# Gathers paced by weighted sums: GpSimd at most twelve gathers ahead instead of four tiles

**Profiler page.** How to read it: one execution, slowest core, us unless ns; L and a number is a source line. 1 busy time by engine, 2 the same in 40 slices (tenths; PEclk the granted TensorE clock), 3 DMA queues, 4 the chain that set the end, 5 groups by cost and what they waited for, 6 DMA issues and landing times. The chain is left out here.

```text
span 2915.8 us, 31873 instructions
## 1 busy us (share of the span) xinstructions
PE 1607.5 (55%) x7386; PEld 1235.9 (42%) x7386; DVE 2380.5 (82%) x8326; ACT 761.5 (26%) x1884; POOL 1961.7 (67%) x2064
## 2 busy tenths in 40 slices
PE   5946635565555545564565545654555445654555
PEld 5936623453334324352344333443344333432444
DVE  5768889999888878888888878888888878888873
ACT  4737612232122212221122212221122111221222
POOL 0000757777777777777777777777777777777774
PEclk8968855786578756775677656775678567775678
DMA  3300223333333333333333333333333333333332
GB/s 135 120 1 3 82 80 105 108 106 106 105 109 105 106 105 105 108 106 106 105 109 105 106 105 108 105 106 106 105 108 106 106 105 108 105 106 106 106 105 76
DMA packets 109528, 291.26 MB, mean 100 GB/s; under 512 B 34128, under 2 KB 41808, under 8 KB 107344
## 3 DMA queue, kind: packets, MB, share of 16 engines
q0 software_dynamic: 98304, 268.57, 32.4%
q1 hardware_dynamic: 10080, 20.97, 2.1%
q10 hardware_dynamic: 1008, 0.33, 0.0%
HBM read 288.69 MB, written 1.05 MB: 99 GB/s over the span
## 5 line engine op out<-in xcount | busy, mean ns | idle before, releaser
L278 POOL DMA_INDIRECT ring<-table,rows x2048 | 1954.1, 954 | 749.5 <-issue 587.2
L732 DVE SCALAR_TENSOR_TENSOR ps<-ring,wgt,ps 128x256 f32<-128x256 f32 x1792 | 865.2, 483 | 319.7 <-DMA ring<-table,rows 293.3
L1526 PE MATMUL ps<-ident,work 128*128 128x128 f32 x1088 | 261.1, 400 | 529.4 <-PEq L1519 529.4
L1526 PEld LDWEIGHTS ps<-ident,work 128*128 128x128 f32 x1088 | 201.7, 211 | 584.8 <-issue 584.8
L1540 PE MATMUL ps<-pts,work 128*128 128x128 f32 x2176 | 422.4, 361 | 35.7 <-PEq L1538 34.9
L1540 PEld LDWEIGHTS ps<-pts,work 128*128 128x128 f32 x2176 | 385.2, 268 | 84.2 <-issue 81.8
L1511 PE MATMUL ps<-work,qT 128*128 128x512 f32 (+3 forms) x576 | 310.7, 680 | 65.2 <-PEq L1508 65.2
L1245 ACT ACTIVATE pts<-ps 128x512 f32<-128x512 f32 (+2 forms) x320 | 168.6, 533 | 337.4 <-ACTq L1244 337.1
L1237 ACT ACTIVATE work<-ps,nmax 128x128 f32<-128x128 f32 (+15 forms) x128 | 149.4, 1167 | 323.0 <-ACTq L1235 323.0
L1503 PE MATMUL ps<-ident,work 128*128 128x128 f32 x128 | 47.4, 370 | 325.0 <-PEq L1501 324.8
L1511 PEld LDWEIGHTS ps<-work,qT 128*128 128x128 f32 x576 | 125.6, 239 | 196.6 <-issue 196.6
(11 more groups left out here) (234 smaller groups left out, 2690.9 us busy)
## 6 DMA issues: line engine op xcount, KB each, us to landing
ring<-table,rows POOLq DMA_INDIRECT x2048, 2.8
staged<-adj_in SPq DMA_DIRECT2D x16, 1024.0 KB, 4.8
xs<-x_in SPq DMA_DIRECT2D x4, 256.0 KB, 7.1
wpkq<-w_pkq SPq DMA_DIRECT2D x8, 128.0 KB
out<-xs SPq DMA_DIRECT2D x1, 832.0 KB, 4.4
keyd<-pk_keys SPq DMA_DIRECT2D x16, 32.0 KB
wo<-w_o SPq DMA_DIRECT2D x8, 64.0 KB
out<-xs SPq DMA_DIRECT2D x1, 192.0 KB, 2.1
```

Of the source, the lines that this page charges most:

```text
L278: nc.gpsimd.indirect_dma_start(ring[:, t % RING, k, :], None, table_d, bass.IndirectOffsetOnAxis(ap=rows[:, t % RING, k:k + 1], axis=0),). ...
L732: return v.scalar_tensor_tensor(out, row, w, acc_ps, ALU.mult, ALU.add)
L1526: ins = m.transpose(ps[:, 2 + (parity + b) % 2, j % 4 * P:(j % 4 + 1) * P], prob[:, t % 2, j * P:(j + 1) * P], ident[:, :])
```

**Timings so far.**

| | before |
|---|---|
| time, median of 3 | 2917.0 us |
| time of the profiled execution | 2917.75 us |
| span of the profiled execution | 2915.8 us |
| GpSimd (POOL) busy | 1961.7 us, 67%, 2064 instructions |
| VectorE (DVE) busy | 2380.5 us, 82%, 8326 instructions |
| TensorE (PE) busy | 1607.5 us, 55% |
| ScalarE (ACT) busy | 761.5 us, 26% |
| DMA queue of the gathers | 98304 packets, 268.57 MB, 32.4% of 16 engines' span |

**Computes.**

```python
# b = 1, n = 2048, DIM = 128, HEADS = 8, NUM_KEYS = 128, top-k 16 of 16 x 16
kv_scores, indices = _pk(x, Wq_pk, pk_keys)        # 16 rows and weights per query and head
ind = indices + offsets[None, None, :, None]       # each head has its own 16384 rows
k = jnp.einsum('bnhk,bnhkd->bnhd', kv_scores, keys_table[ind])
v = jnp.einsum('bnhk,bnhkd->bnhd', kv_scores, values_table[ind])
sim = jnp.einsum('bihd,bjhd->bhij', q, k)          # then causal mask, softmax
out = jnp.einsum('bhij,bjhd->bhid', attn, v)       # then x + out @ Wo
```

**Change tried.** Head 0 gathers as before, now written out ahead of a loop over heads 1 to 7. In that loop GpSimd waits for one count of a new semaphore, `paced`, ahead of every second gather. VectorE gives one count after every second weighted sum, in heads 1 to 7 and for the last six pairs of head 0's last tile. So a pair of gathers starts when the pair of sums six pairs earlier is done. The last six counts of head 7 are not used.

```diff
+PAIR = 2
+LEAD = 6
...
-        slot_free = sem("slot_free")
+        slot_free, paced = sem("slot_free"), sem("paced")
...
-            def gather(t):
+            def gather(t, paired):
 
                 pool.wait_ge(rows_full, 1)
                 pool.sem_inc(rows_full, -1)
                 pool.wait_ge(slot_free, 1)
                 pool.sem_inc(slot_free, -1)
                 for k in range(TOPK):
+                    if paired and k % PAIR == 0:
+
+                        pool.wait_ge(paced, 1)
+                        pool.sem_inc(paced, -1)
                     nc.gpsimd.indirect_dma_start(
                         ring[:, t % RING, k, :], None, table_d,
                         bass.IndirectOffsetOnAxis(ap=rows[:, t % RING, k:k + 1], axis=0),
                     ).then_inc(gathered[t % RING][k // QK], 16)
 
-            with pool.Fori(0, HEADS):
+            for t in range(T):
+                gather(t, False)
+            with pool.Fori(1, HEADS):
                 for t in range(T):
-                    gather(t)
+                    gather(t, True)
...
-            def sum_odd(t, k):
+            def sum_odd(t, k, first):
 
                 settle()
                 sum_rows(t, k).then_inc(dve_done, c.one())
                 settle()
+                if not first or t == T - 1 and k // PAIR >= TOPK // PAIR - LEAD:
+                    dve.sem_inc(paced, 1)
...
                 dve.sem_inc(slot_free, 1)
+                if not first or t == T - 1:
+                    dve.sem_inc(paced, 1)
```

More of the change, by code:

```diff
@@ L806, in step @@
                     v.tensor_copy(kv[:, 0, :], acc[:, 0, :]).then_inc(kv_full, 1)
-                sum_odd(t, 1)
+                sum_odd(t, 1, first)
                 sum_even(t, 2)
@@ L814, in step @@
                     score_max((t - 1) % T)
-                sum_odd(t, 3)
+                sum_odd(t, 3, first)
                 landed(h, t, 1)
@@ L821, in step @@
                     score_max((t - 1) % T)
-                sum_odd(t, 5)
+                sum_odd(t, 5, first)
                 sum_even(t, 6)
@@ L827, in step @@
                     weigh_1((t + AHEAD - 1) % T)
-                sum_odd(t, 7)
+                sum_odd(t, 7, first)
                 landed(h, t, 2)
@@ L834, in step @@
                     weigh_2((t + AHEAD - 1) % T)
-                sum_odd(t, 9)
+                sum_odd(t, 9, first)
                 sum_even(t, 10)
@@ L838, in step @@
                     find_best(a)
-                sum_odd(t, 11)
+                sum_odd(t, 11, first)
                 landed(h, t, 3)
@@ L843, in step @@
                     find_best_replace(a)
-                sum_odd(t, 13)
+                sum_odd(t, 13, first)
                 sum_even(t, 14)
```

**Effect.** New time over old: 1.0048, so close to no change.

| | before | changed |
|---|---|---|
| time, median | 2916.9 us (8 runs, 2912.68 to 2918.33) | 2929.98 us (8 runs, 2926.09 to 2931.38) |
| ratio | | 1.0048, 95% interval 1.0037 to 1.0059 |
| profiled execution, span | 2917.75 us, 2915.8 us | 2929.93 us, 2928.0 us |

The change makes the kernel 0.48% slower, about 13 to 14 us. That is inside the stated range, but in the class "slower by over 0.2%", to which the prediction had given a chance of one in four. Its point value allowed for 1 us.

The account below looks back on a forecast made before the run. The prediction took GpSimd's gathers, 2048 at 1.25 us, 2560 of the 2917 us, to bound the kernel. With added instructions hidden and 1 us lost at head turns, 2917 + 1 = 2918 us, range 2915 to 2934.

Parts of the forecast that it names:

- slower by over 0.2%: Whole kernel: one of three outcome classes, given a chance of 0.25, against 0.70 for within 0.2% and 0.05 for faster.
- the slower case that it named: Heads 1 to 7: the pair's two semaphore instructions show 0.05 us on each of 896 pairs, 45 us, giving 2962 us.
- what bounds the kernel: From head 0's fourth tile on: GpSimd's gathers, 1.25 us apart, set the time, 2560 of the 2917 us.
- a gather that is held up is not made good: GpSimd, at the turns of heads: time lost by a late gather stays lost, 1 us together.
- the semaphore instructions are hidden: GpSimd, heads 1 to 7: two added instructions per pair, 896 pairs, hide behind the 0.95 us of the gather before.
- GpSimd is already never much more than twelve gathers ahead: Whole kernel: GpSimd's lead over VectorE is already about the new limit, so no way to a real gain was seen.
- the turns of the heads: Where a head changes: tightest place for the limit of twelve, a few tenths of a microsecond in some heads, 1 us together.
- 1.0 us to spare: Turn of a head: thirteenth gather at 1618.80, second sum ending at 1617.8, about 1.0 us spare; elsewhere over 2 us.
- a few tenths: Turn of a head: increments and engine handover eat some spare time, costing a few tenths of a microsecond in some heads.

**Why the size of the prediction was wrong, though its range held.**

The changed kernel took 2930 us against 2917, a ratio of 1.0048 (1.0037 to 1.0059); predicted were 2918. That 2930 lies in the stated range of 2915 to 2934 is in part luck: no term of the prediction led there. Its sum allowed 1 us, and the slower case that it named, 45 us, is not what happened.

**Right: what bounds the kernel.** The prediction said that gathers on GpSimd, 1.25 us apart without a pause, set the time, and that a gather that is held up is not made good. With one single wait put in at the entry of head 1, 8.95 us over the usual gap, the kernel became 0.29% slower (0.17 to 0.42), which is 8.5 us (5 to 12); GpSimd's idle time stayed 8.8 us longer over the whole kernel, so the seven heads behind the wait gave nothing back.

**Right on GpSimd: the semaphore instructions are hidden.** The prediction inferred from the tile starts, where four of them do not lengthen the gap of 0.30 us, that two more per pair would not either. With all of them kept and the limit raised to 48 gathers the ratio to the kernel before was 1.0002 (0.9993 to 1.0011), and no gap of GpSimd after 420 us was over 0.3 us. The slower case named as the strongest, 45 us for these instructions, did not come. The Trainium skill, page "Perfetto Trace Analysis", section "DMA Instruction — SWDGE (GPSIMD)", says that GpSimd's sequencer pushes such an instruction into a wait queue and is then free to decode the next, while the engine's cores make the descriptors; the run with the limit at 48 agrees with it, 0.2 us of additional idle time for 896 pairs.

**Wrong: "GpSimd is already never much more than twelve gathers ahead".** This step is the main cause of the miss. It was read off heads 3 and 4, where the two engines go in step, and carried over to the whole kernel. In the kernel before, VectorE starts head 0 late: at 403.73 us GpSimd begins tile 4 while VectorE begins the sums of tile 1, 48 gathers apart. VectorE then takes 16.3 to 18.1 us for a tile and GpSimd 20, so the distance shrinks, but it is still 16 gathers at 643.8 us, exactly where the new limit of twelve takes effect. VectorE waits for a gather for the first time at 725 us. So GpSimd has to stand until VectorE has closed the third pair of head 0's last tile, 9.00 us instead of 0.30: 8.7 of the 14.0 us of additional idle time. The distance was no surplus to be taken away free of charge. It was work that the bounding engine had already done, and waiting for the other one to catch up throws it away. Begin pacing one head later, when the engines are in step, and the long wait is gone: 2920.3 us. Allow sixteen gathers instead of twelve and it is 3.50 us: 2920.65 us. The sign was in the kernel before: between 400 and 640 us VectorE shows no wait for a gather at all, against 175 such waits between 412 and 2880 us, the first of them at 725, so it was behind there and not in step.

**Mis-sized: the turns of the heads.** The prediction found the kind of place, and one of the two gathers that were late there. It gave the thirteenth gather of a head's first tile 1.0 us to spare and everything else over 2 us, and 1 us of loss in all. It cost 5.4 us: ten waits at five turns, each 0.4 to 0.7 us over the usual gap and 4.7 us together, and 0.65 us at a gather without a wait of its own, whose cause is open. Three things were off.

First, the turn into head 4, from which the 1.0 us was read, was not the tightest. These are rows of the kernel before at the turn into head 2, the thirteenth gather of its first tile (978.80) and the first of its second (983.80), each with the sums of which the first is the one that the new limit waits for:

```profile
977.94 0.99 DVE L732 SCALAR_TENSOR_TENSOR ps<-ring,wgt,ps 128x256 f32<-128x256 f32 x2
978.80 0.95 POOL L278 DMA_INDIRECT ring<-table,rows  x1 [0.30 <-issue]
...
983.12 1.00 DVE L732 SCALAR_TENSOR_TENSOR ps<-ring,wgt,ps 128x256 f32<-128x256 f32 x2
983.80 0.95 POOL L278 DMA_INDIRECT ring<-table,rows  x1 [0.30 <-issue]
```

The sums end at 978.41 and 983.60, so 0.4 and 0.2 us were to spare, not 1.0 and over 2. By the same records it was 0.5 and 0.3 us at the turn into head 3, 1.1 and 0.9 into head 4, 0.9 and 0.7 into head 5, 1.1 and 0.9 into head 6.

Second, the handover from VectorE's sum to the start of the released gather was not "a few tenths" but 0.86 us (in the changed kernel's turn into head 4 the sum ended at 1627.86 + 0.47 = 1628.33 and the gather began at 1629.19; at the entry of head 1 it was 0.86 us as well). That alone is more than was to spare at the turns into heads 2 and 3.

Third, the added semaphore instructions took away spare time. With all of them kept and the limit at 48 gathers, where no gather waited for VectorE, the thirteenth gather at the turn into head 4 had 0.37 us to spare instead of 1.06, and at the five turns 0.2 to 0.5 us instead of 0.4 to 1.1. The kernel with one single wait, in which VectorE gives no counts in heads 1 to 7, had 0.4 to 1.1 us like the one before. VectorE needed 1.11 us instead of 1.00 for two sums with an increment between them, and stood 3.59 us for its scores at this turn instead of 3.19; why the scores came later was not traced. An estimate from the spare times before and the handover of 0.86 us: without this loss 0.5 and 0.4 us would have been missing at the thirteenth gathers in heads 2 and 3 and 0.2 us at three gathers behind them, about 1.5 us in all instead of 4.7.

With pacing begun in head 2, the short waits remained alone, 5.0 us of them, and the kernel took 0.14% (0.05 to 0.23) more than the one before, 1.5 to 6.7 us. There is none at the turn into head 7, where VectorE waits only 0.3 us for its scores, and with sixteen gathers allowed there is none at any turn from head 2 on.

So the main cause of the slowdown is the limit, and above all its start: 8.7 us of standing at the first paced gather because VectorE was still 16 gathers behind, and 5.4 us of short waits at five turns. The additional semaphore instructions cost nothing by themselves (ratio 1.0002 with the limit at 48), but those on VectorE, by the estimate above, account for more than half of the short waits' 4.7 us, by using up what was to spare.

**What to carry to other kernels.**

Before a limit is set on how far an engine may run ahead, measure the distance at the moment when the limit takes effect, not in the steady state: the startup leaves another distance behind it. If the engine held back is the one that bounds the kernel, each of its waits is lost for good. The spare time at the tightest place has to be larger than the handover between the engines as measured in the traces (0.86 us here); look for that place at every turn of the loop and not at one (0.2 us at the turn into head 2, 1.1 at that into head 4). And a line in the list of waits with many entries costs only what its entries exceed the usual gap: 816 entries and 248.6 us were worth nothing here.

**What the runs showed of the hardware.**

- From the end of a VectorE sum, over an increment of a semaphore, to the start of a GpSimd gather that waits for it took 0.86 or 0.87 us at each of the eleven gathers of the changed kernel that waited for a count, where a gather whose count is there starts 0.30 us behind the one before.
- In the kernel with the one single wait, that wait stands ahead of the four semaphore instructions with which a tile's gathers begin, and the same way took 1.12 us (sum ended at 649.94 + 0.48 = 650.42, gather at 651.54): 0.26 us more, from one gather alone. Behind a gather that is still busy the same instructions did not lengthen the gap of 0.30 us.
- A semaphore increment between two VectorE sums that settle in between costs about 0.1 us: two such sums took 1.10 to 1.12 us in the changed kernel and 0.99 to 1.01 us before. With the limit at 48 gathers the gathers did not feel it; with twelve it lengthened their waits at the turns of the heads.
